# One row table, one run of 80 tiles and an output ring of 20 in the two wide expert layers

## The edit

Both halves of a wide layer share one table of 80 tiles and one y tensor, and are worked on in one run of 80 tiles. An expert's full tiles of the first half come first, then eight tiles, one for each expert, that take the first half's remainder and as much of the second half as fits, then the second half's other tiles. At least 29 tiles (FULL) need the first half alone; SP waits for the second half's rows before it loads tile 29. POOL sends 20 of the second half's row transfers ahead of the first output and 10 ahead of each further one. The output ring has 20 buffers in place of 12, with those past the first four in the space of other weights. The first half of layer 3 is joined from tile 60 on. PE takes its first tile's expert number once both halves are routed. The diff, cut to its core:

```diff
-YRING = 12
-ROWS_BY = 34
-TILES = -(-((TOPK * NTOK + E * (ROWS - 1)) // ROWS) // UNROLL) * UNROLL
+YRING = 20
+ROWS_PER = 10
+JOIN_AT, JOIN_OVER = 60, 66
+TILES = -(-(HALVES * TOPK * NTOK // ROWS + E) // UNROLL) * UNROLL
+FULL = -(-(TOPK * NTOK - E * (ROWS - 1)) // ROWS)
+SHARED = TOPK * NTOK // ROWS + E
+SEG = 3 * E
...
-        rows_d = [[nc.dram_tensor(f"rows_{l}_{h}", [TILES * ROWS, RW // 2], I32).ap() for h in range(HALVES)] for l in range(SPARSE, NL)]
-        y_d = [nc.dram_tensor(f"y_{h}", [TOPK * NTOK, C], FP32).ap() for h in range(HALVES)]
+        rows_d = [nc.dram_tensor(f"rows_{l}", [TILES * ROWS, RW // 2], I32).ap() for l in range(SPARSE, NL)]
+        y_d = nc.dram_tensor("y", [HALVES * TOPK * NTOK, C], FP32).ap()
...
-        late = wD[1][:, :].bitcast(FP32)
+        late = w01[:, 0:2 * (YRING - UNROLL) * SUB * C].bitcast(FP32)
...
-        def inner(l, h):
-
-            if (l, h) == (NL - 1, 1):
-                todo, begin, over = [LN1 + k / 4 for k in range(8)], 5 * G, 8 * G
-            else:
-                todo, begin, over = stages(SPARSE), G, INNER * G
+        def inner():
+
+            todo, begin, over = [LN1 + k / 4 for k in range(8)], JOIN_AT * G, JOIN_OVER * G
             return [-1] * begin + [todo[min(len(todo), -(-(v + 1) * len(todo) // over)) - 1] for v in range(NSLOT - begin)]
...
+            def rows_sent(l, h):
+
+                n = m_of(l, h)
                 sp.wait_ge(first_sent[0], 16 * PARTS[0][1] * (n + 1))
                 sp.wait_ge(first_sent[1], 16 * (NT - PARTS[0][1]) * (n + 1))
                 sp.wait_ge(s["second_sent"], 16 * NT * (n + 1))
+
+            def moe(l):
+                tb = tile_base(l)
+                ahead = 2
+                mixed = (FULL - UNROLL - ahead) // UNROLL
+
+                def load(t, i, k):
+
+                    r = (k + t) % UNROLL
+                    wait_from(sp, s["xT_done"], i * UNROLL + (tb + k + t - UNROLL + 1))
+                    sp.dma_start(xs[r][:, :].bitcast(I32), rows_d[l - SPARSE][ds((i * UNROLL + (k + t)) * ROWS, ROWS), :].rearrange(
+                        "(p s) c -> p (s c)", s=SUB)).then_inc(xs_ld[r], 16)
+
+                rows_sent(l, 0)
                 for k in range(UNROLL):
                     load(0, 0, k)
 
                 for k in range(ahead):
                     load(UNROLL, 0, k)
-                if h > 0:
-                    bring(l, 0)
 
                 def body(i, last=False):
                     for k in range(UNROLL):
+                        if i is mixed and i * UNROLL + k + UNROLL + ahead == FULL:
+                            rows_sent(l, 1)
                         if not (last and k + ahead >= UNROLL):
                             load(UNROLL + ahead, i, k)
                 body(0)
-                with sp.Fori(1, LOOPS - 2) as i:
+                with sp.Fori(1, mixed) as i:
+                    body(i)
+                body(mixed)
+                with sp.Fori(mixed + 1, JOIN_AT // UNROLL - 2) as i:
+                    body(i)
+                bring(l, 0)
+                with sp.Fori(JOIN_AT // UNROLL - 2, LOOPS - 2) as i:
                     body(i)
                 body(LOOPS - 2, last=True)
 
             def bring(l, h):
 
-                ended = tile_base(l, h) + TILES
+                ended = tile_base(l) + (SHARED if h == 0 else TILES)
                 for t in range(ended - YRING, ended):
                     r, before = ring(t)
                     sp.wait_ge(y_st[r], before + 16 * SUB)
...
-            def back(l, h, aside, early):
-
-                for _ in range(early):
-                    next(aside, None)
-                todo = TOPK * NT - early
+            def back(l):
+
+                rows = scatter(l, 1)
                 for t in range(TILES):
-                    for _ in range(min(todo, (t + 1) * todo // ROWS_BY) - min(todo, t * todo // ROWS_BY)):
-                        next(aside, None)
-                    pool.wait_ge(s["y_done"], tile_base(l, h) + t + 1)
-                    r = ring(tile_base(l, h) + t)[0]
+                    for _ in range(ROWS_PER if t > 0 else EARLY + ROWS_PER):
+                        next(rows, None)
+                    pool.wait_ge(s["y_done"], tile_base(l) + t + 1)
+                    r = ring(tile_base(l) + t)[0]
                     for u in range(SUB):
-                        pool.indirect_dma_start(y_d[h], bass.IndirectOffsetOnAxis(ids[h][:, t * SUB + u:t * SUB + u + 1], 0),
-                                                ysb[r][:, u * C:(u + 1) * C], None, bounds_check=TOPK * NTOK - 1,
+                        pool.indirect_dma_start(y_d, bass.IndirectOffsetOnAxis(ids[:, t * SUB + u:t * SUB + u + 1], 0),
+                                                ysb[r][:, u * C:(u + 1) * C], None, bounds_check=HALVES * TOPK * NTOK - 1,
                                                 oob_is_err=False).then_inc(y_st[r], 16)
...
-            back(2, 0, scatter(2, 1), EARLY)
-            back(2, 1, iter(()), 0)
+            back(2)
             low_weights()
             for _ in scatter(3, 0):
                 pass
-            back(3, 0, scatter(3, 1), EARLY)
-            back(3, 1, iter(()), 0)
+            back(3)
...
-                link(v.tensor_tensor(cv, bc(r8[:, 0, :], MAXE), bt(kc("thr"), E), ALU.is_gt))
-                link(v.tensor_reduce(r8[:, 1, :], cv, AX.X, ALU.add))
-                link(v.tensor_tensor_scan(r8[:, 2, :], one.broadcast_to([P, E]), r8[:, 1, :], 0.0, ALU.mult, ALU.add))
-                link(v.tensor_tensor_scan(r8[:, 3, :], one.broadcast_to([P, E]), r8[:, 0, :], 0.0, ALU.mult, ALU.add))
-                link(v.tensor_tensor(r8[:, 4, :], r8[:, 2, :], r8[:, 1, :], ALU.subtract))
-                link(v.tensor_tensor(r8[:, 5, :], r8[:, 0, :], r8[:, 3, :], ALU.subtract))
-                link(v.scalar_tensor_tensor(r8[:, 5, :], r8[:, 4, :], float(ROWS), r8[:, 5, :], ALU.mult, ALU.add))
-                link(v.tensor_tensor(incl[:, :, :], incl[:, :, :], bc(r8[:, 5, :], NT), ALU.add))
+                left, home, room = (part[:, k, :] for k in range(3))
+                count, tiles, ends, off = (r8[:, k, :] for k in range(4))
+                begin, jump = r8[:, 4, :], r8[:, 5, :]
+                if h == 0:
+                    link(v.tensor_scalar(off, count, float(1 - ROWS), None, ALU.add))
+                else:
+                    link(v.tensor_tensor(off, count, room, ALU.subtract))
+                link(v.tensor_tensor(cv, bc(off, MAXE), bt(kc("thr"), E), ALU.is_gt))
+                link(v.tensor_reduce(tiles, cv, AX.X, ALU.add))
+                link(v.tensor_tensor_scan(ends, one.broadcast_to([P, E]), tiles, 0.0, ALU.mult, ALU.add))
+                link(v.tensor_tensor_scan(off, one.broadcast_to([P, E]), count, 0.0, ALU.mult, ALU.add))
+                link(v.tensor_tensor(off, count, off, ALU.subtract))
+                link(v.tensor_tensor(incl[:, :, :], incl[:, :, :], bc(off, NT), ALU.add))
+                if h == 0:
+                    last = ends[:, E - 1:E]
+                    link(v.tensor_copy(seg[:, 0:E], ends))
+                    link(v.tensor_scalar(seg[:, E:2 * E], kc("up8"), last, None, ALU.add))
+                    link(v.scalar_tensor_tensor(left, tiles, float(-ROWS), count, ALU.mult, ALU.add))
+                    link(v.tensor_scalar(room, left, -1.0, float(ROWS), ALU.mult, ALU.add))
+                    link(v.tensor_scalar(home, seg[:, E:2 * E], float(ROWS), float(-ROWS), ALU.mult, ALU.add))
+                    link(v.tensor_scalar(off, tiles, float(ROWS), None, ALU.mult))
+                    link(v.scalar_tensor_tensor(jump, ends, float(-ROWS), home, ALU.mult, ALU.add))
+                    link(v.scalar_tensor_tensor(begin, ends, float(ROWS), off, ALU.mult, ALU.subtract))
+                    link(v.tensor_tensor(home, home, left, ALU.add))
+                    bound = off
+                else:
+                    link(v.tensor_scalar(seg[:, 2 * E:], ends, seg[:, 2 * E - 1:2 * E], None, ALU.add))
+                    link(v.tensor_tensor(jump, ends, tiles, ALU.subtract))
+                    link(v.tensor_tensor(jump, jump, kc("up8"), ALU.subtract))
+                    link(v.tensor_scalar(jump, jump, float(E), float(ROWS), ALU.add, ALU.mult))
+                    begin, bound = home, room
+                over = ex[:, 0:E * NT].rearrange("p (e t) -> p e t", e=E)
+                link(v.tensor_tensor(over, incl[:, :, :], bc(bound, NT), ALU.is_ge))
+                link(v.tensor_tensor(over, over, bc(jump, NT), ALU.mult))
+                link(v.tensor_tensor(incl[:, :, :], incl[:, :, :], bc(begin, NT), ALU.add))
+                link(v.tensor_tensor(incl[:, :, :], incl[:, :, :], over, ALU.add))
...
-                ev = eidf.rearrange("p (t e) -> p t e", e=E)
-                link(v.tensor_tensor(ev, bt(r8[0:1, 2, :], NEID), bc(kc("tile", 1), E), ALU.is_le))
-                link(v.tensor_reduce(eidr, ev, AX.X, ALU.add))
+                if h == 0:
```

(133 more changed lines are left out.)

16 lines of the change are left out of this document (1 added, 15 removed).

## What the kernel has to compute

```python
def _L3_ffn_ref(x, router_w, w1, w2, w3):
    flat = x.reshape(-1, C)
    logits = flat @ router_w.T
    probs = jax.nn.softmax(logits, axis=-1)
    topk_probs, topk_idx = jax.lax.top_k(probs, TOP_K)          # TOP_K = 2 of 8
    topk_probs = topk_probs / (jnp.sum(topk_probs, axis=-1, keepdims=True) + 1e-09)
    onehot = jax.nn.one_hot(topk_idx, N_EXPERTS, dtype=flat.dtype)
    gates = jnp.einsum('nk,nke->ne', topk_probs, onehot)
    h = jax.nn.silu(jnp.einsum('nc,ehc->neh', flat, w1)) * jnp.einsum('nc,ehc->neh', flat, w3)
    return jnp.einsum('ne,nec->nc', gates, jnp.einsum('neh,ech->nec', h, w2)).reshape(B, T, C)
```

## Where the time went without the edit

| | |
|---|---|
| time before, median of 3 | 2186.96 us (2184.5 to 2187.88) |
| the profiled execution, its own time | 2194.57 us |
| its span | 2192.7 us |
| granted TensorE clock, mean | 0.813 |
| busy PE / DVE / ACT / POOL | 1575.5 / 1723.9 / 1357.5 / 967.6 us |
| matmuls on PE | 16820 |
| tiles loaded in layers 2 and 3 | 176 |

### One profiled run, no edit

The page is one execution under the profiler, slowest core; times in us unless marked ns, Lnnn a source line. Parts: engine busy times, 40 slices in busy tenths (PEclk is TensorE's granted clock), DMA queues, the critical chain, the costliest instruction groups (busy, mean ns, idle before and its releaser), DMA issues.

```text
span 2192.7 us, 50079 instructions
## 1 busy us (share of the span) xinstructions
PE 1575.5 (72%) x16820; PEld 1176.3 (54%) x16820; DVE 1723.9 (79%) x2989; ACT 1357.5 (62%) x2471; POOL 967.6 (44%) x920
## 2 busy tenths in 40 slices
PE   4467678677777676786399988993323499987994
PEld 3334345344444344344388877883222388876884
DVE  3657776886876758787789987999778789988996
ACT  0246665676787767695278876885220178876884
POOL 1014343442221312274077774555228677773553
PEclk8568776787898758697599999997555599998997
DMA  7000000000000300000011112111100111112112
GB/s 319 0 26 2 1 27 1 1 1 1 1 1 1 129 1 1 5 27 21 3 41 41 39 30 74 30 30 53 71 2 22 28 40 40 42 30 67 31 32 93
DMA packets 53097, 77.24 MB, mean 35 GB/s; under 512 B 14905, under 2 KB 37642, under 8 KB 50206
## 3 DMA queue, kind: packets, MB, share of 16 engines
q1 hardware_dynamic: 30658, 43.26, 6.3%
q0 software_dynamic: 22208, 30.81, 4.2%
HBM read 40.89 MB, written 35.19 MB: 35 GB/s over the span
## 4 chain that ended last, share of the span: by engine, by line
PE 34%; DVE 18%; issue 4%; ACT 2%; POOL 1%; DMA 1%; SPq 0%; POOLq 0%; DVEq 0%; ACTq 0%
PE bank L1668 11%; PE bank L1669 10%; PE bank L1682 5%; PE bank L1684 3%; DVE tmp L1110 2%; DVE x L1349 2%; PE bank L1564 1%; POOL y L635 1%; PE bank L1422 1%; PE bank L1654 1%; DVE tmp L1087 1%; DVE xn L936 1%; DVE st L934 1%; DVE xn L955 1%; DVE hl L1338 1%
## 5 line engine op out<-in xcount | busy, mean ns | idle before, releaser
L651 POOL TENSOR_TENSOR x<-x,ysb 128x256 f32<-128x256 f32 x248 | 236.5, 953 | 667.6 <-DVE ysb L1355 660.1
L801 ACT ACTIVATE hb<-bank,bias_sb 128x512 f32<-128x512 f32 x432 | 300.7, 696 | 217.6 <-issue 110.6
L598 POOL DMA_INDIRECT rows<-rowsb,pos x288 | 306.5, 1064 | 203.2 <-DVE pos L1212 116.7
L635 POOL DMA_INDIRECT y<-w1d,ids x232 | 254.1, 1095 | 166.3 <-DVE w1d L1262 110.8
L1272 DVE TENSOR_TENSOR act<-bank,act 114x512 f32<-114x512 f32 x352 | 241.7, 687 | 93.1 <-ACT act L819 51.0
L819 ACT ACTIVATE act<-bank 114x512 f32<-114x512 f32 x352 | 210.3, 598 | 161.6 <-PE bank L1669 152.5
L1668 PE MATMUL bank<-xT,gA 128*114 128x256 f16 x1056 | 288.3, 297 | 15.6 <-issue 2.6
L1669 PE MATMUL bank<-xT,gB 128*114 128x256 f16 x1056 | 273.6, 279 | 0.0
L1668 PE MATMUL bank<-xT,uA 128*114 128x256 f16 x1056 | 267.0, 278 | 8.9 <-DVE act L1272 8.8
L1669 PE MATMUL bank<-xT,uB 128*114 128x256 f16 x1056 | 269.7, 279 | 0.0
L1682 PE MATMUL bank<-dW,hl 114*128 x2112 | 257.2, 222 | 5.2 <-DVE hl L1276 5.1
(11 more groups left out here) (252 smaller groups left out, 3594.1 us busy)
## 6 DMA issues: line engine op xcount, KB each, us to landing
xs<-rows SPq DMA_DIRECT2D x176, 65.0 KB
stage<-up SPq DMA_DIRECT2D x8, 1368.0 KB, 7.9
rows<-land POOLq DMA_DIRECT2D x8, 1137.5 KB, 17.6
rows<-rowsb,pos POOLq DMA_INDIRECT x288
y<-w1d,ids POOLq DMA_INDIRECT x232, 2.4
stage<-down SPq DMA_DIRECT2D x2, 1368.0 KB
rowsb<-y SPq DMA_DIRECT2D x4, 640.0 KB, 6.0
rows<-land POOLq DMA_DIRECT2D x4, 585.0 KB, 20.4
```

The costliest lines, as they stand in the source:

```text
L598: pool.indirect_dma_start(rows_d[l - SPARSE][h], bass.IndirectOffsetOnAxis(pos[h][:, k, j:j + 1], 0), words(h)[:, j * RW // 2:(j + 1) * RW ...
L635: pool.indirect_dma_start(y_d[h], bass.IndirectOffsetOnAxis(ids[h][:, t * SUB + u:t * SUB + u + 1], 0), ysb[r][:, u * C:(u + 1) * C], None ...
L651: pool.tensor_tensor(xv, xv, tg[u % 2], ALU.add).then_inc(s["added"], 1)
L801: ins = a.activation(dst[:, 0:SPAN * P], PB[w % 3][:, :], ACT.Gelu, scale=1.0 / WSCALE, bias=b1T[l][:, at:at + 1])
```

## Measured

The kernel now needs 3.6% less time.

The changed kernel takes 2108.23 us (median of 4 runs, 2105.09 to 2113.82) against 2187.42 us of the kernel before beside it (4 runs, 2184.5 to 2190.04): ratio 0.9641, 95% interval 0.9617 to 0.9665, or 79 us less. The profiled executions are 2194.57 us before and 2105.09 us after, spans 2192.7 and 2102.7 us. They lie further apart (90 us) than the medians, because one is above all four runs of its kernel and the other is the fastest of its four.

What follows compares the result with a forecast made beforehand. TensorE was taken to set the pace in the wide layers, with POOL close behind. The terms summed as 2187 - 70 - 33 - 3 + 20 = 2101 us; the forecast was 2102 us, range 2086 to 2124.

Steps and rivals of the forecast that it cites:

- 16 tiles at 4.36 us, 70 us: Wide layers: 16 of 176 tiles go, each 4.36 us of TensorE's pace, all on the path, saving 70 us.
- The seam of 33 us: Between the two passes: PE waits for the second half's rows, sent late by POOL; 15 and 18 us lost, now saved.
- More routing, 15 us: DVE ahead of the run: about 5 us more for the first half, 4 for the second; 15 us exposed over both layers.
- a later start, 5: Start of the run: PE starts later because it needs both halves routed, costing 5 us.
- the sum of 20: Ahead of the runs: 15 us of more routing plus 5 us of PE's later start, added to the time.
- The 2 to 3 us expected of the first half's routing in layer 2: Layer 2: perhaps half of the first half's about 5 us of extra routing is exposed.
- The join of layer 3's first half, 3 us: Layer 3: the join cost 6 us; most now falls behind the last tile, beside the outputs' drain, gaining about 3.
- "Little stall" at tile 29: Second half's rows: POOL needs about 112 us from routing, tile 29 is wanted at about 118; little stall, within the range.
- the way to 2200 us by slower transfers: Opening burst: POOL's transfers half as long again, PE stands some 50 us at tile 29 per layer; any slower end 0.03.
- The 86 us of the prediction's sum: Whole kernel: the gain in 2187 - 70 - 33 - 3 + 20 = 2101 us.

## Afterwards

### Why the prediction was right, and which step of it was not

The prediction was 2102 us, within 2086 to 2124; 2108 was measured. Main cause: the run over the tiles became shorter by 51.5 us in layer 2 and 58.6 us in layer 3, through 16 tiles fewer (70 to 73 us when they alone were put back) and through a seam that no longer holds TensorE up. Routing and a later start gave back 20 us. (Stretches are read from the profiled executions, which lie 90 us apart; the medians lie 79 apart.)

- **16 tiles at 4.36 us, 70 us: right.** With eight tiles more in each layer, empty ones, the changed kernel took 2181.6 us in place of 2108: 73 us, or 70 when each is taken against the kernel before beside it, which is 4.4 to 4.6 us a tile; the trace shows 4.40 us in layer 2. An empty tile takes as long as a full one. So of the 79 us nearly all is the number of tiles, and the seam pays for the routing with 6 to 9 us left over.
- **The seam of 33 us: its size was right, its cause was wrong.** The seam is the stretch around the change from a layer's first pass to its second, where 513 and 479 matmuls passed in 60 us in place of 688; it now holds 686 and 684. This is the step that failed: "PE waits for the second half's rows, which POOL sends late". From the kernel before, 1200 to 1330 us, the waits of SyncE's queue (SPq) and of TensorE, and then SyncE's transfers:

```profile
SPq L528 <- DMA rows<-rowsb,pos: 18.5, 1, 18.5
SPq L551 <- DMA y<-w1d,ids: 12.1, 4, 4.0
SPq L551 <- DMA y<-ysb,ids: 6.8, 2, 3.8
PE bank L1654 <- DMA xs<-rows: 10.6, 1, 10.6
```

```profile
1283.38 12.17 SPq L523 DMA_DIRECT2D xs<-rows  x6
1314.72 0.33 SPq L557 DMA_DIRECT2D rowsb<-y  x1
...
1316.51 12.72 SPq L523 DMA_DIRECT2D xs<-rows  x5
```

POOL did send the rows late: SyncE waited 18.5 us for them and loaded the second pass's first tile at 1283.4 us. But TensorE was busy with the first pass until 1293.5 us and turned that tile right then, without a wait, so the rows' lateness cost it nothing. What it then waited for, 10.6 us in layer 2 and 11.0 in layer 3, was the load of a later tile. SyncE issues its transfers in order; ahead of that load stood the transfers that bring y back, and these waited until POOL had sent the first pass's last outputs (the wait ended at 1314.7 us). The load, issued at 1316.5 us, then took 6.7 us beside those of y. With the rows sent early and a ring of 20 but two passes as before, nothing was gained (ratio 0.9997). With the bringing of y moved behind the load of tile 21 (and layer 3's join from tile 5 to tile 22), the kernel before became 22 us faster. And with y brought back eight tiles earlier, as many tiles after the first half's last one as in the kernel before, the changed kernel became 19 us slower. The change takes the seam away because it asks for y 14 tiles after the last tile that the first half needs, when POOL has caught up (in layer 2 it waits for VectorE's outputs from 1318.7 us on, and SyncE fetches y at 1332.9), and because nothing is drained between the halves (some 4 us in each layer). That the whole 33 us went was luck for the prediction: its reason names the rows, and rows sent earlier did not do it alone, while the later fetch of y, which did most of it, is in none of its terms.
- **More routing, 15 us, and a later start, 5: the sum of 20 was right, its parts were not, and that is luck.** Against 15 and 5 the traces show about 11 and 9. By the traces the second half's routing is 3.6 us longer in each layer (from VectorE's 0/1 mask "mt", with which a half's rows are counted, 14.2 us to the first product before, which followed it at once, and 17.8 us to TensorE's first transpose after) and the first half's shows as 3.7 us in layer 3 (from the last eviction of layer 2 to the mask of layer 3's second half); TensorE's wait for the last expert number costs another 4.6 us in each layer, since the first turn, matmuls and activation no longer run beside the routing (the first product comes 4.6 us after the first transpose). The 2 to 3 us expected of the first half's routing in layer 2, woven beside the dense layer, cannot be read from two traces: that layer's last mask came 1.8 us earlier, and in the traces of five kernels in one run it lies anywhere from 1082.3 to 1089.2 us.
- **The join of layer 3's first half, 3 us: about right.** The run of layer 3 saved 7 us more than layer 2; 3 of these are its longer seam (18 against 15 us), the other 4 fit the join, whose stretch has 672 matmuls now and had 614; the end behind the last tile grew by 1.8 us. It was not tried alone.
- **"Little stall" at tile 29, the first that may need the second half's rows: right, and it hangs on two things.** In the changed kernel TensorE has no wait for a load there. With a ring of 12 VectorE waited 18 us in layer 2 for buffers whose outputs had not landed, and the kernel took 2145 us. With 3 row transfers for each output in place of 10 TensorE waited 30 us in one piece for tile 29's rows, and the kernel took 2171 us. The one takes back two fifths to half of the gain, the other three quarters to four fifths. But the way to 2200 us by slower transfers did not come: POOL kept its 46 instructions in 60 us.

The 86 us of the prediction's sum lie between the medians' 79 and the 90 of the two profiled executions. What moved single executions within their 9 us is left open.

### What to carry to other kernels

Where an engine only issues transfers, look at what stands in its order ahead of the next load: a store-back that waits for a slow engine holds up every load behind it, and moving it some tiles later brought back 22 us of a seam of 33 here. The profile books the wait on the late load; whom that load waited for shows in the chain, read back past it, and in the waits of the issuing engine's own queue. And when work padded to whole tiles sets the pace, count the tiles first: here 16 of them were worth 70 us, and the whole seam 33.

### What the runs showed of the hardware

With two passes, the larger ring and the rows sent early, TensorE stood for 12 us between the passes of layer 2. The granted clock was 0.52 over the next 6 us, and 40 matmuls passed where 77 had in the 6 us before the wait; by this estimate (37 of 77 matmuls in 6 us) the stall cost some 3 us beyond its own length.

POOL's indirect transfers kept their rate while it had work waiting: 44 to 47 instructions in each 60 us of the changed kernel from 1100 to 1280 us, each some 0.98 us busy and 0.30 us of issue. An output landed 2.3 us after its issue (median; 2.1 to 3.9 us in the kernel before from 1100 to 1330 us). The Trainium skill, "Perfetto Trace Analysis", section "DMA Instruction — SWDGE (GPSIMD)", says that the profiler's end for such an instruction is the end of writing its descriptors and not of the data's movement. The trace agrees, as the landing is more than a microsecond behind the busy end. It is the landing that frees a buffer: with a ring of 12 VectorE's waits ended there, though of the longest, 11.2 us, most was POOL's backlog and not the 2.3 us.

The five kernels that work through both halves in one run, which share nearly all work ahead of the wide layers, reached the first product of layer 2 anywhere from 1104.7 to 1111.6 us. A difference of a few microseconds between two single traces that falls ahead of a change is therefore no reading.
